# Weighing two pairs of windows at once, with four buffers of probabilities, in a fused two-layer MetaFormer kernel

## What was changed

`probs` gets four buffers (`p % 4`). The weighing of pair 0 moves from iteration 1 to iteration 2, that of pair 2 from 3 to 4, that of pair 4 from 5 to 6; there it stands right before the weighing of pairs 1, 3 and 5. Pairs 6 and 7 are weighed alone, as before. ScalarE's exponents wait for the weighing of four pairs ago, not of two. The room comes from `h16c` and `h8c`, buffers of the second part, which are laid over `queries`.

The constants are loaded in three pieces, in strips 0, 2 and 3, behind the values and keys of the next strip. VectorE takes them in iteration 4 of strips 1, 3 and 4. The load of the fourth strip of x into its buffer (`load_x(2)`) moves behind the first loads of keys and values.

```diff
-        probs = sb("probs", [128, 2, NH + 1, 128])
+        probs = sb("probs", [128, 4, NH + 1, 128])
-        h16c = sb("h16c", [128, 4, 512], F16)
-        h8c = sb("h8c", [128, NK, 2, 512], F8)
+        h16c = queries_flat[:, 0:1024].bitcast(F16).rearrange("p (i n) -> p i n", n=512)
+        h8c = queries_flat[:, 1024:1024 + NK * 256].bitcast(F8).rearrange("p (k u n) -> p k u n", k=NK, u=2)
...
-            def load_constants():
-
-                load(staged[0], "layer_0", layer_loaded[0])
-                load(staged[1], "layer_1", layer_loaded[1])
-                load(tables[:, :], "tables")
+            def load_layer(layer):
+
+                load(staged[layer], f"layer_{layer}", layer_loaded[layer])
...
                 load_residual(n)
-                if n == 0:
-                    load_constants()
                 if on.ahead:
                     load_values(n + 1, 0)
                     load_keys(n + 1, 1)
+                if n in (0, 2):
+                    load_layer(n // 2)
+                if n == 3:
+                    load(tables[:, :], "tables")
                 if on.x3:
                     load_x(n + 3)
-
-            load_x(2)
...
             load_values(0, 0)
+            load_x(2)
             load(wp[0:PROW, :], "wp", wp_loaded)
...
-                    mm(pv[tok_, at:at + NH * VC], probs[0:C, p % 2, NH, tok_],
+                    mm(pv[tok_, at:at + NH * VC], probs[0:C, p % 4, NH, tok_],
...
-                                  probs[:, p % 2, i, tok_], vmain[:, 2 * p + half, i, :],
+                                  probs[:, p % 4, i, tok_], vmain[:, 2 * p + half, i, :],
...
                             flip_heads(n - 1, 1)
-                        weigh(n, 0)
                     if p == 2:
                         if b1:
                             project(n - 1, 1)
                         if ahead:
                             make_queries(n + 1, 0)
+                        weigh(n, 0)
                         weigh(n, 1)
-                    if p in (3, 4):
+                    if p == 3 and ahead:
+                        make_queries(n + 1, 1)
+                    if p == 4:
                         if ahead:
-                            make_queries(n + 1, p - 2)
-                        weigh(n, p - 1)
+                            make_queries(n + 1, 2)
+                        weigh(n, 2)
+                        weigh(n, 3)
...
                         flip_heads(n, 0, b1)
-                        weigh(n, 4)
                         if ahead:
                             make_queries(n + 1, 4)
...
                             flip_x(n + 2, 0)
+                        weigh(n, 4)
                         weigh(n, 5)
...
-                if p >= 2 or on.b1:
-                    act.wait_ge(pv_ready.sem, pv_ready.at(n, p - 1))
-                run(probs[:, p % 2, 0:NG, :].rearrange("p i n -> p (i n)"),
+                if p >= 4 or on.b1:
+                    act.wait_ge(pv_ready.sem, pv_ready.at(n, p - 3))
+                run(probs[:, p % 4, 0:NG, :].rearrange("p i n -> p (i n)"),
                     flipped[:, 0, 0:NG * 128], ACT.Exp).then_inc(exp_ready.sem, 1)
...
-            def later_weights():
+            def second_weights():
 
                 dve.wait_ge(layer_loaded[1], 16)
-                dve.sem_inc(gate, 1)
+                cast_weights(1)
+
+            def take_tables():
+
                 dve.wait_ge(const_loaded, 16)
                 V.tensor_scalar(alpha, alpha, -1.0, None, ALU.mult)
                 V.tensor_scalar(beta, beta, -1.0, None, ALU.mult)
-                cast_weights(1)
                 V.tensor_copy(wfa[:, 0:C], wft).then_inc(weights_cast, 1)
...
-                    if p == 1 and n == 1:
-                        later_weights()
...
+                    if p == 4 and n in (1, 3, 4):
+                        (first_weights, None, second_weights, take_tables)[n - 1]()
                     if p == 5:
                         normalise(n, 0)
-                        if n == 0:
-                            first_weights()
```

More of the change, by code:

```diff
@@ L1409, in exponents @@
                 act.wait_ge(flip_ready.sem, flip_ready.at(n, 2 * p + 1))
-                if p >= 2 or on.b1:
-                    act.wait_ge(pv_ready.sem, pv_ready.at(n, p - 1))
-                run(probs[:, p % 2, 0:NG, :].rearrange("p i n -> p (i n)"),
+                if p >= 4 or on.b1:
+                    act.wait_ge(pv_ready.sem, pv_ready.at(n, p - 3))
+                run(probs[:, p % 4, 0:NG, :].rearrange("p i n -> p (i n)"),
                     flipped[:, 0, 0:NG * 128], ACT.Exp).then_inc(exp_ready.sem, 1)
                 act.wait_ge(flip_ready.sem, flip_ready.at(n, 2 * p + 2))
-                run(probs[:, p % 2, NG:NH + 1, :].rearrange("p i n -> p (i n)"),
+                run(probs[:, p % 4, NG:NH + 1, :].rearrange("p i n -> p (i n)"),
                     flipped[:, 1, :], ACT.Exp).then_inc(exp_ready.sem, 1)
```

## What the kernel has to compute

```python
# layer 0
x = x + halo_attention(layernorm_c(x))     # per window: softmax(q k^T + relative terms) v, then a projection
t = tokens(x)
t = t + ffn(layernorm(t), W1, b1, W2, b2)  # h = relu(q16(q8(t) q8(W1)) + q8(b1)); y = q16(q8(h) q8(W2)) + q8(b2)
# layer 1
x = image(t)
x = x + cluster(layernorm_c(x))            # cosine similarity to 4 centres, best one only, aggregate, project
t = tokens(x)
out = image(t + ffn(layernorm(t), ...))
```

## Baseline

| | us |
|---|---|
| time, median of 3 runs | 951.24 |
| lowest and highest run | 950.71, 956.1 |
| the profiled execution: its time | 944.62 |
| the profiled execution: span of its slowest cores | 942.5, 942.6 |
| TensorE matmul busy | 851.0 (90%) |
| TensorE weight load busy (overlaps matmul) | 706.1 (75%) |
| VectorE busy | 721.6 (77%) |
| ScalarE busy | 562.3 (60%) |
| GpSimd busy | 338.9 (36%) |
| chain that ended last: TensorE, VectorE, issue | 75%, 14%, 6% |
| TensorE busy from 360 to 420 us (strips) | 59.61 of 60 |
| VectorE busy from 360 to 420 us | 46.20 of 60 |

### Its profile

The page is one execution under the profiler, slowest core; times in us unless marked ns, Lnnn a source line. Parts: engine busy times, 40 slices in busy tenths (PEclk is TensorE's granted clock), DMA queues, the critical chain, the costliest instruction groups (busy, mean ns, idle before and its releaser), DMA issues.

```text
span 942.5 us, 41565 instructions; the slowest of 8 cores (929.8 to 942.6 us)
## 1 busy us (share of the span) xinstructions
PE 851.0 (90%) x16869; PEld 706.1 (75%) x16869; DVE 721.6 (77%) x2404; ACT 562.3 (60%) x1141; POOL 338.9 (36%) x624
## 2 busy tenths in 40 slices
PE   7879999999999999999999999999977995777675
PEld 7668887887888888888888888888866993444443
DVE  6435877878788787877868787777855796899995
ACT  4423474664746556474655747566343781699997
POOL 3232425455353554525345552542313000222120
PEclk9877999999999999999999999999995997788875
DMA  4563444525344352534425344342227020022221
GB/s 108 71 114 78 84 85 72 118 63 105 75 106 112 62 122 55 119 79 92 111 59 122 67 113 101 71 100 46 89 68 271 10 95 1 1 97 92 99 84 68
DMA packets 110705, 82.09 MB, mean 87 GB/s; under 512 B 86330, under 2 KB 95782, under 8 KB 110518
## 3 DMA queue, kind: packets, MB, share of 16 engines
q1 hardware_dynamic: 110518, 79.45, 36.0%
HBM read 43.24 MB, written 26.21 MB: 74 GB/s over the span
## 4 chain that ended last, share of the span: by engine, by line
PE 75%; DVE 14%; issue 6%; ACT 3%; POOL 0%; DMA 0%; ACTq 0%; SPq 0%; DVEq 0%; POOLq 0%
PE scores_x L827 12%; PE flipped L846 10%; PE pv L872 9%; PE bank L806 8%; PE pv L866 4%; PE bank L768 3%; PE misc L901 3%; PE bank L777 3%; PE flipped L1038 3%; PE bank L809 2%; PE bank L1162 2%; PE bank L757 2%; PE flipped L849 1%; PE flipped L1049 1%; PE misc L887 1%
## 5 line engine op out<-in xcount | busy, mean ns | idle before, releaser
L1858 DVE TENSOR_REDUCE maxes<-scores_x 128x6 f32<-128x864 f32 x128 | 134.0, 1047 | 75.6 <-PE scores_x L827 70.1
L1412 ACT ACTIVATE probs<-flipped 128x384 f32<-128x384 f32 x128 | 62.3, 487 | 128.5 <-PE flipped L846 122.8
L827 PE MATMUL scores_x<-keys,queries 64*64 64x144 f32 x3072 | 129.5, 298 | 7.3 <-issue 5.6
L1866 DVE TENSOR_TENSOR shifted<-scores_x,maxes 128x768 f32<-128x768 f32 x128 | 121.2, 947 | 0.0
L846 PE MATMUL flipped<-ident,shifted 128*128 128x128 f32 x768 | 114.8, 286 | 0.0
L872 PE MATMUL pv<-vmain,probs 128*64 128x17 f32 x3072 | 108.5, 209 | 2.3 <-issue 2.3
L827 PEld LDWEIGHTS scores_x<-keys,queries 64*64 64x64 f32 x3072 | 93.9, 136 | 20.7 <-issue 15.3
L872 PEld LDWEIGHTS pv<-vmain,probs 128*64 128x64 f32 x3072 | 106.8, 140 | 2.5 <-issue 2.5
L806 PE MATMUL bank<-xt,wq 97*32 97x64 f32 x2880 | 103.9, 224 | 4.0 <-issue 4.0
L809 PE MATMUL bank<-xr,wq 97*32 97x64 f32 x2880 | 104.2, 224 | 1.5 <-issue 1.4
L806 PEld LDWEIGHTS bank<-xt,wq 97*32 97x32 f32 x2880 | 87.5, 112 | 18.8 <-issue 17.0
(11 more groups left out here) (287 smaller groups left out, 1958.9 us busy)
## 6 DMA issues: line engine op xcount, KB each, us to landing
vmain<-v_kept SPq DMA_DIRECT2D x96, 102.0 KB, 2.3
v_kept<-v_new SPq DMA_DIRECT2D x16, 430.3 KB
xn_kept<-xn SPq DMA_DIRECT2D x16, 388.0 KB, 4.0
x_tok<-tok_dram SPq DMA_DIRECT2D x16, 384.0 KB, 4.1
x_kept<-x SPq DMA_DIRECT2D x16, 384.0 KB, 5.2
x_new<-x_dram SPq DMA_DIRECT2D x14, 409.2 KB
keys<-kst SPq DMA_DIRECT2D x96, 53.2 KB
queries<-xn_kept SPq DMA_DIRECT2D x13, 388.0 KB, 5.2
```

The costliest lines, as they stand in the source:

```text
L827: last = mm(score[e][64 * j:64 * j + 64, g * NKEY:(g + 1) * NKEY], queries[64 * e:64 * e + 64, par, g, w, :], keys[64 * e:64 * e + 64, g, ...
L1412: run(probs[:, p % 2, 0:NG, :].rearrange("p i n -> p (i n)"), flipped[:, 0, 0:NG * 128], ACT.Exp).then_inc(exp_ready.sem, 1)
L1858: V.tensor_reduce(maxes[:, p % 2, :, :], sc, AX.X, ALU.max).then_inc(max_ready.sem, 1)
L1866: V.tensor_tensor(shifted[:, p % 2, :, :].rearrange("p (e g) k -> p e g k", e=2), sc[:, :, :, 0:MAIN], maxes[:, p % 2, :, :, None].to_broa ...
```

## Timing with the edit

Run time went up by 1.8%.

The kernel after takes 969.05 us (median), the kernel before 950.98 us beside it: ratio 1.0183, 95% interval 1.0127 to 1.0238. The change made the kernel slower by about 17 us, by the ratio; the interval is clear of 1 and lies on both sides of 2%. A time given as a median is over all runs, while a ratio leaves out the runs in a slower state that some runs of every kernel here fall into (of the four of the kernel after, one of 982.22 us).

A forecast was written before the change was run, and what follows sets the result against it. The prediction took TensorE to bound a steady strip. From 951.2 us it added 12 for net waits and took off 2 for merges and 4 for the start: 957 us, range 943 to 968.

The forecast's parts named there:

- The direction: Whole kernel: 957 us predicted against 951.2; chances faster 0.2, same 0.48, slower 0.32.
- the wait: Iterations 1 and 3: TensorE waits for VectorE's subtraction before the scores, 0.74 us and about half a us.
- the waiting of today: Iteration 2 before the change: a wait of about 0.4 us, which the second weighing would fill.
- its case for a faster kernel: Iterations 1, 3 short of VectorE in some strips only, costlier switches, strip 0 clock kept up: about 941 us; chance 0.2.
- 4 us of gain at the start: Strip 0 and iteration 1 of strip 1: stops hidden and other casts moved out, 4 us saved.
- two stops in strip 0, of 1.55 and 1.65 us: Strip 0: 1.55 us ahead of the first weighing, 1.65 us late waiting for first-layer constants; both would go.
- The saving of a merge: Iterations 2, 4 and 6: each merge saves a switch between kinds of matmul, 0.05 us, 2 us over 47 merges.
- the first term: Steady strips: net loss from waits for VectorE, 0.9 us a strip, 12 us over 13 to 14 strips.

## Review

### Why the prediction was wrong

**The direction and the wait were right.** The prediction said that a weighing (the values of a pair of windows times its probabilities) taken out of iterations 1 and 3 of a strip's eight would come back as a wait for VectorE, because the scores have one buffer and VectorE is still subtracting: 0.74 us after iteration 1, about half a us after iteration 3, less the 0.4 us of waiting that the kernel has today. Measured in the kernel after: 0.73 us in 13 strips of each core, and 0.45 us (median) in most. That is 14.2 us a core in strips 1 to 14, against 0.9 us before, so 13.3 us of new waits where the prediction had 12. That the two agree so well is in part luck: the new waits were put at some 17 us and came to 14.2, and the waiting of today, read from one strip, was put at some 5 us and was 0.9. These waits are the main cause of the slowdown, and the largest term of it in the traces: 969.05 us beside 950.98, ratio 1.0183 (1.0127 to 1.0238). Three runs bear it out. With every weighing in its old place and the rest of the change kept, the kernel took as long as before (1.0027, 0.998 to 1.0074). With only pairs 4 and 5 weighed together, where VectorE has slack, it did too (1.0011, 0.9969 to 1.0053). With only pair 0 put back, the wait after iteration 1 went and the one after iteration 3 grew from 0.45 to 0.83 us, and the kernel stayed slow (1.0166, 1.0034 to 1.0297).

**The step that failed first: the clock stood in the sum at nothing.** The prediction priced a wait at its own length and named the clock only as a gain, in its case for a faster kernel. In one strip of the trace a wait of 0.77 us and, 4 us after it, a stop of 2.26 us inside the doubled weighing stood ahead of 7 us in which the granted clock was 0.51. 34 of 112 strips hold such a stretch at 1.2 GHz, 5 before; they take 43.8 us and the others 40.9. That is about 8 us more than before in the 14 strips, and it was in no term of the sum. Some 5 of the 8 us come with the moved weighings: with every weighing in its old place and the rest of the change kept, 19 strips hold such a stretch.

Where the moved weighings bring the clock down is narrow: of the 32 strips 3, 6, 9 and 12 of the eight cores, 26 hold a stretch at 1.2 GHz, and none before. It took the wait and the two weighings together: with most of VectorE's statistics of iterations 1 and 2 left out, so that the wait after iteration 1 was gone, 4 of the 32 held one; with pair 0 back in iteration 1, so that a single weighing stood in iteration 2, 5 did. The wait alone mostly cost no clock: 74 of the 104 waits after iteration 1 stand in strips at full clock throughout.

**The second: 4 us of gain at the start.** The prediction counted on two stops in strip 0, of 1.55 and 1.65 us, going away. Strip 0 did get shorter, by 5 us (48 to 43), but not by that: TensorE's stops in it fell only from 6.6 to 5.7 us in sum, and most of the rest goes with less time at 1.2 GHz, 8.2 us instead of 15.7. So the size was met by luck, and a second trace of the kernel after has 46.4 us. Nor is it a gain of the whole kernel. With every weighing alone and the constants in pieces, strip 0 took 44.4 us and strips 1 to 4 together 8.4 us longer than before, and the whole took no less than before. Strip 1, which now holds the first layer's casts, was 1.5 us longer; what delays strips 1 to 4 was not taken apart. The moved x load adds a wait that the prediction did not have: in strip 0 VectorE waited for it until 50.9 us, and the scores stood 3.94 us.

**Missed too: stops inside a group.** They grew from 6.5 to 9.9 us a core in strips 1 to 14. The trace shows no semaphore for them; see below. That the moved weighings add to their sum is not shown: it was 10.0 us with every weighing alone, and 14.5 in a second trace of the kernel after. What they changed is the place: 6.2 us a core lay inside weighings (8.5 in the second trace), against 2.1 with every weighing alone and 1.7 before.

**The saving of a merge was put too low.** 0.05 us a merge was estimated, 2 us in all, from no row. Two weighings in a row took 1.87 us and a single one 0.99, so a merge saves 0.11 us; at full clock and without its stops a strip was 0.31 us shorter, 4.3 us in 14 strips. The Trainium skill, in "TensorEngine Tiling (Array Packing)", Key Properties, says that a change of tiling mode drains TensorE. The trace agrees in direction: the merge takes away one change into the weighing's mode and one out of it.

**The sum.** In strips 1 to 14: 13.3 us of waits for VectorE, 3.4 us of stops inside groups, about 8 us of clock, less 4.3 us of saved switches, is 20.4 us; less 5 us in strip 0 and with about 1 us at the edges, 17 us. The forecast of 957 us had the first term about right, the second and third at nothing, and the start as lasting; 969 us lies just outside its range, which ended at 968. Against the run with every weighing alone the count is simpler: strips 1 to 14 take 11.5 us more, of which the waits are 12.5 and the clock 5, and 6 are saved at full clock.

**What stays open.** With most of VectorE's statistics of iterations 1 and 2 left out, the wait after iteration 1 was gone, and the kernel took 958.94 us; but with every weighing alone the same cut gave 952.51 us. The merged weighings still cost some 10 us there by the ratios (give or take 5; in the traces strips 1 to 14 differ by 4 us on four of the cores), of which a wait of 0.43 us after iteration 3 (77 times on eight cores, 3.5 us a core) explains less than half; and why the cut gained some 10 us (the ratio to the kernel before fell from 1.0027 to 0.9923) where VectorE hardly kept TensorE waiting is not explained.

### What to carry to other kernels

Before moving work of the busiest engine out of one step into the next, look up when the other engine's result for that step arrives: in a loop with a single buffer between two engines the freed time is worth only what the other engine is early. An average share hides this: VectorE was busy for 77% of the span and yet set the pace in iterations 1 to 3 of eight. And look at what stands next to a new stop of TensorE: most waits of 0.73 us stood in strips that kept the full clock (74 of 104), but in every third strip, where a second stop followed inside the doubled weighing, 26 of 32 lost half the clock for some microseconds. And a gain in one stretch of one trace is worth little by itself: strip 0 took 43 us in one execution of the kernel after and 46.4 in another.

### What the runs showed of the hardware

TensorE's stops in the middle of a group, which the profile ends with "issue", go with its instruction loads. The instruction queue moved 136 packets of 16 KB in the kernel after. Of the 60 stops over 0.4 us inside a group in strips 1 to 14 of its eight cores, 53 ended 1.2 to 1.7 us after such a packet had landed (median 1.43 us); before, 45 of 50 did (1.46 us). The stop of 2.26 us in strip 6 fell in 7 us in which the DMA engines were busy for 0.87, against 0.40 in the 26 us ahead of it. That a late packet causes the stop is read from this match alone; no run moved the packets.

The Trainium skill, in "Runtime: NRT & Kernel Launch", Instruction fetch mechanics, says that an engine streams its instructions in 16 KiB blocks and that crossing a block is mostly hidden. The trace agrees on the blocks, and that most crossings are hidden; but here the stops that ended 1.2 to 1.7 us after a packet add up to 5.5 us a core in strips 1 to 14 before the change and 9.0 us after it.
